# The last edge of each token by one-hot products instead of running maxima, in a fused vision-transformer kernel

## What was changed

The host now lays the edges out so that edge number j * 128 + p lies in partition p, column j. VectorE writes a one-hot row over 98 tokens for each edge (in four operations of 16 columns, into a tile that later holds expert weights), and a power of 4 for each edge by its place in the partition, in two columns for the two groups of partitions and two for the two halves of the tokens. At the end of slot 0, TensorE multiplies each column's 128 x 98 one-hot block by its 128 x 4 powers. At the start of slot 1, VectorE reads the exponent of each sum, which tells the highest edge of the group, and takes the maximum over the 64 columns and 2 groups. The gather of the attributes moves from the start of slot 2 to the middle of slot 1 on GpSimd. The making of the bias stays at the start of slot 2 on VectorE, and its turn on TensorE stays in slot 2.

```diff
@@ vector, before the slots
-            v.tensor_tensor(edge_key, edge_ok[:, 0], tok_no[:, 1:EJ + 1], ALU.mult).then_inc(edge_step, 1)
-            def edge_hits(first, end):
-                for j in range(first, end, 2):
-                    for a in range(2):
-                        v.tensor_scalar(edge_hit[:, a], tok_no16, edge_f[:, 1, j + a:j + a + 1],
-                                        edge_key[:, j + a:j + a + 1], ALU.is_equal, ALU.mult).then_inc(edge_step, 1)
-                    for a in range(2):
-                        v.tensor_tensor(edge_last16[:, a], edge_last16[:, a], edge_hit[:, a],
-                                        ALU.max).then_inc(edge_step, 1)
-            edge_hits(0, EJ // 4)
+            QJ = EJ // 4
+            for part in range(4):
+                js = slice(QJ * part, QJ * (part + 1))
+                v.tensor_tensor(edge_hot[:, js], edge_tok[:, js].rearrange("p (j o) -> p j o", o=1).to_broadcast(
+                    [P, QJ, HALF]), tok_no.rearrange("p (o n) -> p o n", o=1).to_broadcast([P, QJ, HALF]),
+                    ALU.is_equal).then_inc(hot_edges, 1)
+                if part == 0:
...
+                    for g in range(2):
+                        for c in range(2):
+                            v.tensor_scalar(edge_power[:, :, g, c], edge_half[:, c], powers[:, g:g + 1], None,
+                                            ALU.mult).then_inc(edge_step, 1)
@@ vector
-            def column_bias():
-                dve.wait_ge(edge_T, 2)
-                v.tensor_reduce(last[:, 0], ps[0:HALF, TURNED, 0:2 * P].rearrange("p (c e) -> p c e", c=2),
-                                AX_X, ALU.max).then_inc(edge_max, 1)
+            def last_edges():
+                dve.wait_ge(edge_T, 1)
+                v.tensor_scalar(edge_bits, ps[0:HALF, S1, 0:4 * EJ].bitcast(I32), 23, None,
+                                ALU.logical_shift_right).then_inc(edge_step, 1)
...
+                v.tensor_copy(edge_exp, edge_bits).then_inc(edge_step, 1)
...
+                v.scalar_tensor_tensor(edge_key, edge_exp, 0.0, order_no, ALU.is_gt, ALU.mult).then_inc(edge_step, 1)
...
+                v.tensor_tensor(edge_key, edge_key, edge_exp, ALU.add).then_inc(edge_step, 1)
...
+                v.tensor_reduce(last[:, 2], edge_key.rearrange("p (j c) -> p c j", c=2), AX_X, ALU.max).then_inc(
+                    edge_step, 1)
...
+                v.tensor_scalar(last[:, 0], last[:, 2], 0.5, None, ALU.mult).then_inc(edge_max, 1)
...
+            def column_bias():
                 dve.wait_ge(attr_in, 32)
@@ vector, slot
                 if t == 1:
-                    edge_hits(EJ // 4, EJ // 2)
+                    last_edges()
                 if t == 2:
-                    edge_hits(EJ // 2, EJ)
-                    edge_end()
                     column_bias()
@@ gpsimd, slot
-                if t == 2:
-                    edge_attributes()
                 if i6.live:
...
+                if t == 1:
+                    edge_attributes()
                 if i0.live:
@@ tensor
+            def edge_sums():
+                for j in range(EJ):
+                    if j % (EJ // 4) == 0:
+                        pe.wait_ge(hot_edges, 4 * j // EJ + 1)
+                    if j == 0:
+                        pe.wait_ge(edge_step, 14)
+                    last_ = mm(ps[0:HALF, S1, 4 * j:4 * (j + 1)], edge_hot[:, j],
+                               edge_power[:, j].rearrange("p g c -> p (g c)"), start=True, stop=True)
+                last_.then_inc(edge_T, 1)
             def edge_turn():
                 pe.wait_ge(xncols_ready, 2)
-                pe.wait_ge(edge_T, 1)
-                for c in range(2):
-                    last_ = tr(ps[0:HALF, TURNED, c * P:(c + 1) * P], edge_last[:, c * HALF:(c + 1) * HALF], ident[:])
-                last_.then_inc(edge_T, 1)
@@ tensor, end of a slot
+                    if s == 7 and t == 0:
+                        edge_sums()
```

More of the change, by code:

```diff
@@ L91, in strip, with vit_block @@
     return h // QUAD, slice(STRIP * (h % QUAD), STRIP * (h % QUAD) + ROW_END)
-def vit_block(nc, x, wtok, wqkv, wo, gw1, gw2, wexp, w2, b2, cols, rows, edges, attr, ebw, consts, tri,
+def vit_block(nc, x, wtok, wqkv, wo, gw1, gw2, wexp, w2, b2, cols, rows, edges, edge_c, attr, ebw, consts, tri,
               tokens, out):
@@ L145, in vit_block @@
         edge_ok = room1[:, 4 * EJ:8 * EJ].rearrange("p (a j) -> p a j", a=4)
[L146 to L152, removed]
+        edge_high = room1[:, 8 * EJ:9 * EJ]
+        edge_tok = room1[:, 9 * EJ:10 * EJ]
+        edge_half = room1[:, 10 * EJ:12 * EJ].rearrange("p (c j) -> p c j", c=2)
+        edge_power = room1[:, 12 * EJ:14 * EJ].bitcast(BF16).rearrange("p (j g c) -> p j g c", g=2, c=2)
+        edge_const = room1[:, 14 * EJ:18 * EJ + HALF + 2]
+        tok_no, powers, order_no = edge_const[:, 0:HALF], edge_const[:, HALF:HALF + 2], edge_const[0:HALF, HALF + 2:]
+        KEYS = 18 * EJ + HALF + 2
+        edge_bits = room1[0:HALF, KEYS:KEYS + 4 * EJ].bitcast(I32)
+        edge_exp = room1[0:HALF, KEYS + 4 * EJ:KEYS + 8 * EJ]
+        edge_key = room1[0:HALF, KEYS + 8 * EJ:KEYS + 12 * EJ]
+        assert KEYS + 12 * EJ <= WR * WW
+        edge_hot = w2_s[:].rearrange("p e d -> p (e d)")[:, 0:EJ * HALF // 2].bitcast(BF16).rearrange(
+            "p (j n) -> p j n", j=EJ)
         last = sb("last", [HALF, 3, 2])
@@ L237, in vit_block @@
         edge_step, edge_max, attr_in = sem("edge_step"), sem("edge_max"), sem("attr_in")
+        hot_edges = sem("hot_edges")
         edge_T, bias_T, bias_done = sem("edge_T"), sem("bias_T"), sem("bias_done")
@@ L324, in _ @@
             sp.dma_start(tokens_s[:], tokens).then_inc(tokens_in, 16)
-            sp.dma_start(plan_in[:], consts[:, P + 2 * NPAIR + N + 1:]).then_inc(steps_in, 16)
+            sp.dma_start(plan_in[:], consts[:, P + 2 * NPAIR:]).then_inc(steps_in, 16)
             def slot(t, it):
@@ L447, in _ @@
             act.dma_start(edge_i, edges).then_inc(c_edge, 16)
-            act.dma_start(tok_no, consts[:, P + 2 * NPAIR:P + 2 * NPAIR + N + 1]).then_inc(c_edge, 16)
+            act.dma_start(edge_const, edge_c).then_inc(c_edge, 16)
             act.dma_start(ebw_s[:], ebw[0:1, :].to_broadcast([HALF, 4 * H]).rearrange(
@@ L579, in _ @@
             v.tensor_copy(edge_f, edge_i).then_inc(edge_step, 1)
-            v.tensor_copy(tok_no16, tok_no[:, 0:N]).then_inc(edge_step, 1)
-            v.memset(edge_last16, 0.0).then_inc(edge_step, 1)
-            dve.wait_ge(edge_step, 3)
+            dve.wait_ge(edge_step, 1)
             for j in range(2):
                 v.tensor_scalar(edge_ok[:, j], edge_f[:, j], 0.0, None, ALU.is_ge).then_inc(edge_step, 1)
-            dve.wait_ge(edge_step, 5)
+            v.tensor_scalar(edge_high, edge_f[:, 1], float(HALF), None, ALU.is_ge).then_inc(edge_step, 1)
+            dve.wait_ge(edge_step, 4)
+            v.scalar_tensor_tensor(edge_tok, edge_high, -float(HALF), edge_f[:, 1], ALU.mult, ALU.add).then_inc(
+                edge_step, 1)
             for j in range(2):
@@ L588, in _ @@
                                        ALU.is_lt, ALU.mult).then_inc(edge_step, 1)
-            dve.wait_ge(edge_step, 7)
-            v.tensor_tensor(edge_ok[:, 0], edge_ok[:, 2], edge_ok[:, 3], ALU.mult).then_inc(edge_step, 1)
-            dve.wait_ge(edge_step, 8)
-            v.tensor_tensor(edge_key, edge_ok[:, 0], tok_no[:, 1:EJ + 1], ALU.mult).then_inc(edge_step, 1)
-            dve.wait_ge(edge_step, 9)
-            def edge_hits(first, end):
-                for j in range(first, end, 2):
-                    before = 9 + 2 * j
-                    for a in range(2):
-                        if j:
-                            dve.wait_ge(edge_step, before - 1 + a)
-                        v.tensor_scalar(edge_hit[:, a], tok_no16, edge_f[:, 1, j + a:j + a + 1],
-                                        edge_key[:, j + a:j + a + 1], ALU.is_equal, ALU.mult).then_inc(edge_step, 1)
-                    for a in range(2):
-                        dve.wait_ge(edge_step, before + 1 + a)
-                        v.tensor_tensor(edge_last16[:, a], edge_last16[:, a], edge_hit[:, a],
-                                        ALU.max).then_inc(edge_step, 1)
@@ L610, in edge_end @@
[L610 to L619, removed]
@@ L621, in _ @@
-            edge_hits(0, EJ // 4)
+            dve.wait_ge(edge_step, 5)
+            QJ = EJ // 4
[5 more added lines that the diff above has]
+                if part == 0:
+                    dve.wait_ge(edge_step, 7)
+                    v.tensor_tensor(edge_ok[:, 0], edge_ok[:, 2], edge_ok[:, 3], ALU.mult).then_inc(edge_step, 1)
+                    dve.wait_ge(edge_step, 8)
+                    v.tensor_tensor(edge_half[:, 1], edge_ok[:, 0], edge_high, ALU.mult).then_inc(edge_step, 1)
+                    dve.wait_ge(edge_step, 9)
+                    v.tensor_tensor(edge_half[:, 0], edge_ok[:, 0], edge_half[:, 1], ALU.subtract).then_inc(edge_step, 1)
```

(35 more changed lines are left out.)

## The computation

```python
def _edge_col_bias(edge_index, edge_attr, eb_w, eb_b, n):     # n = 196
    eb = edge_attr @ eb_w.T + eb_b
    src, tgt = (edge_index[0], edge_index[1])
    valid = (src >= 0) & (src < n) & (tgt >= 0) & (tgt < n)
    order = jnp.where(valid, jnp.arange(edge_index.shape[1]), -1)
    tgt_safe = jnp.where(valid, tgt, 0)
    last = jnp.full((n,), -1, dtype=order.dtype).at[tgt_safe].max(order)
    hit = last >= 0
    gathered = eb[jnp.maximum(last, 0)]
    return jnp.where(hit[:, None], gathered, 0.0)

h = tok(x)                                       # patch embedding, K = 768
h = h + attn(layernorm(h), col_bias)             # scores + col_bias.T[None, :, None, :]
h = h + ffn(layernorm(h))                        # two of eight experts for each token
```

## The kernel as it stood

| | |
|---|---|
| three runs | 1124.42, 1123.33 and 5675.75 us, median 1124.42 |
| profiled execution | 1129.74 us, span in the trace 1127.9 us |
| TensorE matmul busy | 1061.8 us (94%) |
| VectorE busy | 846.4 us (75%) |
| ScalarE busy | 696.7 us (62%) |
| GpSimd busy | 492.6 us (44%) |

### Profiler output for the unedited kernel

The page is one execution under the profiler, slowest core; times in us unless marked ns, Lnnn a source line. Parts: engine busy times, 40 slices in busy tenths (PEclk is TensorE's granted clock), DMA queues, the critical chain, the costliest instruction groups (busy, mean ns, idle before and its releaser), DMA issues.

```text
span 1127.9 us, 36265 instructions
## 1 busy us (share of the span) xinstructions
PE 1061.8 (94%) x11605; PEld 887.0 (79%) x11605; DVE 846.4 (75%) x3560; ACT 696.7 (62%) x1846; POOL 492.6 (44%) x909
## 2 busy tenths in 40 slices
PE   4399999999999999999999999999992999999997
PEld 3277788787787787887887877877751999999997
DVE  6646888888888888888888888888865566666665
ACT  1126666666666666666666666666651666666665
POOL 2112344444454454454454454454433444454444
PEclk9569999999999999999999999999975999999999
DMA  8111222332332232231221221221003788878884
GB/s 252 43 44 45 62 91 87 95 122 87 93 125 87 91 126 87 89 113 60 61 86 60 60 87 60 60 87 39 17 23 89 211 234 233 231 216 238 238 230 129
DMA packets 69785, 126.55 MB, mean 112 GB/s; under 512 B 12122, under 2 KB 36357, under 8 KB 69600
## 3 DMA queue, kind: packets, MB, share of 16 engines
q1 hardware_dynamic: 40992, 71.30, 20.7%
q10 hardware_dynamic: 18400, 33.21, 10.9%
q0 software_dynamic: 10208, 19.71, 5.3%
HBM read 100.63 MB, written 25.10 MB: 111 GB/s over the span
## 4 chain that ended last, share of the span: by engine, by line
PE 71%; DVE 16%; issue 6%; DVEq 4%; DMA 1%; POOL 1%; ACT 1%; SPq 0%; POOLq 0%; ACTq 0%
PE ps L936 18%; PE ps L896 12%; PE ps L910 9%; PE ps L998 4%; PE ps L1062 4%; DVE patches L847 4%; DVE patches L850 4%; DVE patches L859 3%; PE ps L1022 3%; DVE patches L856 3%; PE ps L1004 3%; PE ps L976 2%; PE ps L1018 2%; DVEq L843 2%; PE ps L1057 2%
## 5 line engine op out<-in xcount | busy, mean ns | idle before, releaser
L775 DVE TENSOR_REDUCE rowmax<-ps 98x4 f32<-98x784 f32 x256 | 248.6, 971 | 104.9 <-PE ps L936 104.6
L530 ACT ACTIVATE room<-ps 98x784 f32<-98x784 f32 x256 | 211.0, 824 | 122.2 <-PE ps L943 115.4
L936 PE MATMUL ps<-kside,qside 18*98 18x196 f32 x2048 | 237.3, 350 | 1.8 <-DVE kside L655 1.4
L943 PE MATMUL ps<-qside,kside 18*98 18x196 f32 x2048 | 234.2, 346 | 0.3 <-ACT room L530 0.3
L415 POOL DMA_INDIRECT xsort<-room,pos_i x128 | 128.7, 1005 | 198.0 <-DVE room L697 170.5
L557 ACT ACTIVATE room<-ps,room 128x128 f32<-128x128 f32 x500 | 142.9, 369 | 83.4 <-PE ps L1085 83.4
L936 PEld LDWEIGHTS ps<-kside,qside 18*98 18x98 f32 x2048 | 151.5, 162 | 40.5 <-issue 27.6
L439 POOL DMA_INDIRECT h_out<-patches,room x125 | 122.1, 977 | 138.0 <-DVE patches L859 132.8
L896 PE MATMUL ps<-patches,wtok_s 128*128 128x196 f32 x768 | 158.0, 344 | 9.0 <-DMA ident<-consts_in 8.5
L943 PEld LDWEIGHTS ps<-qside,kside 18*98 18x98 f32 x2048 | 149.7, 160 | 1.5 <-ACT room L530 1.0
L1096 PE MATMUL ps<-w_s,room 128*128 x1000 | 138.2, 281 | 1.1 <-ACT room L557 0.6
(11 more groups left out here) (150 smaller groups left out, 1944.1 us busy)
## 6 DMA issues: line engine op xcount, KB each, us to landing
patches<-x_in SPq DMA_DIRECT2D x64, 588.0 KB, 3.8
room<-wexp_in ACTq DMA_DIRECT2D x125, 258.0 KB
room<-xsort SPq DMA_DIRECT2D x125, 130.0 KB
w_s<-w_in SPq DMA_DIRECT2D x28, 256.0 KB, 4.0
b_s<-b_in SPq DMA_DIRECT2D x28, 128.0 KB, 4.3
xsort<-room,pos_i POOLq DMA_INDIRECT x128, 3.2
h_out<-patches,room POOLq DMA_INDIRECT x125
xsort<-filler SPq DMA_DIRECT2D x1, 1950.0 KB, 10.5
```

What stands on the lines that cost most here:

```text
L530: nc.scalar.activation(probs[:, h:h + 2].rearrange("p h c n -> p h (c n)"), ps[0:HALF, S2:S2 + 2, 0:2 * N], ACT.Exp, scale=float(HD) ** -0 ...
L775: v.tensor_reduce(rowmax[:, img.ring2].rearrange("p c h f -> p h c f")[:, 2 * p:2 * p + 2, :, ROW_MAX], ps[0:HALF, S1:S1 + 2, 0:2 * N].rea ...
L936: last_ = mm(ps[0:HALF, S1 + j, c * N:(c + 1) * N], qside[part, rows_.ring, g, half], kside[part, rows_.ring, g, :], start=True, stop=True)
L943: last_ = mm(ps[0:HALF, S2 + j, c * N:(c + 1) * N], kside[part, turned_.ring, g, half], qside[part, turned_.ring, g, :], start=True, stop= ...
```

## Measured

The edit saved 1.3% of the run time.

| | before | with the change |
|---|---|---|
| median | 1127.41 us (20 runs) | 1114.8 us (20 runs) |
| ratio to before | | 0.9869, 95% interval 0.9846 to 0.9892 |
| profiled execution | 1129.74 us, span 1127.9 us | 1115.97 us, span 1114.2 us |

The change makes the kernel 1.31% faster (1.08 to 1.54%). This is within the 2% that counts as the same here, and well clear of the noise. The ratio is taken over fast executions alone, so it is not the quotient of the two medians (0.9888), which also count slower ones. On the page of the changed kernel TensorE's second slice now stands at 7 tenths instead of 3, and little else moves. The rows by digit are tenths of busy time in 40 slices.

What follows compares the result with a forecast made beforehand. It took VectorE's chain of waits before the first scores as the bound: second embedding ending near 37, plus 2.3 us, gives scores near 39.3, about 12 us earlier, perhaps 1 more from the clock: 1111.5 us, range 1102 to 1118.

Steps and rivals of the forecast that it cites:

- the 39.3 forecast: Start of the first attention scores: second embedding ends near 37, plus some 2.3 us, about 12 us earlier than 51.62.
- The passes held the chain: First two slots: waits run through VectorE, 13.99 us from 29.19 on behind compare-and-max pairs; all 64 passes are removed.
- The four compares delay the statistics of slot 0 by 1.75 us: VectorE, slot 0: four compares of 1.9 us plus about 1.5 us of preparations; statistics begin near 17.5 instead of 15.75.
- The 64 products run from 18 to 25 us and put 4.5 to 5 us on the path: TensorE, ahead of slot 1's transposes: 64 small products, about 7 us from 0.109 us each, 4.5 to 5 on the path.
- The forecast's own case against the gain: The 64 products on TensorE cost 0.2 us each, which would leave 1118 us; slower was given 0.02.
- The rest of slot 1 keeps its length: After the products: slot 1 unchanged in length, so TensorE ends the second embedding near 37 instead of 32.4.
- The gather lands before TensorE is through with its second embedding: Decoding (six operations) and gather run beside slot 1's projections and should land before the second embedding ends, near 37.
- What stays is the turn of the bias and its two additions: Between the end of the second embedding and the first scores: some 2.3 us remain, giving scores near 39.3.
- The clock rises as much earlier as the scores, or a little more: TensorE's clock, 0.50 until near 78, rises 12 us earlier or a little more: nothing lost, perhaps 1 us gained.
- The rival: Denser slot 1 brings TensorE's full clock soon after the scores begin: another 10 us, 1101; over 2% faster, chance 0.1.

## Afterwards

### Why the prediction was right

The prediction said 1111.5 us in a range of 1102 to 1118; the median is 1114.8, a ratio of 0.9869 (0.9846 to 0.9892) to before. The kernel before then stood at 1124.42 us, the median of three runs; over 20 runs it is 1127.41, so the step between the medians is 12.6 us where 12.9 was forecast. The main cause of the measured outcome is the one it named: VectorE's passes of compare and maximum kept TensorE waiting ahead of the first attention scores, and with all 64 replaced by 64 small products on TensorE, the scores start 14.75 us earlier (51.62 to 36.87 us). Everything behind follows unchanged: from the first scores to the end of the first part it is 813.7 us before and 813.5 after.

The mechanism held; that the number came so near is partly luck. The terms ahead of the scores missed by 0.7 to 2.8 us and in part cancelled, the scores came 2.4 us sooner than the 39.3 forecast, and a second part that happened to take 1.2 us longer brought the traced span back to 13.7 us less.

- **The passes held the chain.** Shown. In the kernel before with the 48 passes of slots 1 and 2 (the second and third step of the pipeline) left out and nothing added, the scores came 9.9 us sooner, counted from the first embedding product, the span fell by 10.9 us, and the ratio to before was 0.9878 (0.9841 to 0.9915). The rest of the 14.75 us goes with the gather and the decoding that now run beside slot 1: with the gather alone put back into slot 2, 2.8 to 3.2 us of it were lost. The remaining 2 us were not taken apart.
- **The four compares delay the statistics of slot 0 by 1.75 us.** The number came out (2.0 us, 15.75 to 17.76), by luck. By the forecast's own terms, 7.7 and 1.5 us in place of 16 passes that took 6.6, it would have been 2.6. VectorE's work ahead of the statistics grew by some 0.7 us only, with compares of 1.7 us where 1.9 was estimated; the other 1.3 us is that the edge loads landed at 8.24 instead of 6.95. The delay did little harm either: the normalised rows were ready at 21.16, while TensorE was at its products until 22.2.
- **The 64 products run from 18 to 25 us and put 4.5 to 5 us on the path.** Too high in size, and mostly not on the path. The estimate took 0.109 us each from a float32 weight load with 32 columns. Measured are 0.085 us, 5.46 us together, and they start at 16.88, beside the last compares. So slot 1 starts at 22.20, 2.1 us later than before, and some 1.2 us of that is the later normalised rows; the products themselves cost about 1 us of their 5.46. Only what goes beyond lies on the path: made twice, they took 5.34 us more and the scores came 4.9 us later (5.9 counted from the first product). This term is mostly why the scores came sooner than forecast. The forecast's own case against the gain, products of 0.2 us each, did not come.
- **The rest of slot 1 keeps its length.** Nearly: from its transposes to the end of the second embedding it is 11.4 us instead of 12.3, because that embedding ran at the full clock, in 1.19 us instead of 1.94.
- **The gather lands before TensorE is through with its second embedding.** Wrong, by little. Taken from the kernel before it would have cost 2.21 us; it cost 4.88 us beside the writes that fill the sorting buffer, and 2.31 us when issued later, with those done. It came last, and TensorE waited 1.00 us for the bias. In a second trace of the changed kernel it took 3.6 us and TensorE did not wait.
- **What stays is the turn of the bias and its two additions, 2.3 us.** Right: 2.32 us (34.55 to 36.87).
- **The clock rises as much earlier as the scores, or a little more, worth perhaps 1 us.** The first half is right in the profiled execution: near 64.2 instead of 78.5, 27 us after the first scores in both. No further gain came of it. The second part of the kernel took 1.2 us longer, so the span fell by 13.7 and not 14.9; over eight traces that part varies by 1.7 us.
- **The rival: the denser slot 1 brings the full clock soon after the scores begin, 1101 us.** It did not happen in the traces taken, but its mechanism is real. With 16 products of constants in TensorE's three short waits ahead of the scores, the clock stayed at 1.00 and the kernel took 1103.9 us, a ratio of 0.9781 (0.9739 to 0.9823). In the changed kernel TensorE still idles 3.3, 1.0 and 1.4 us there. The changed kernel's shorter executions, near 1106 us with a mean clock of 0.968 to 0.977, suggest that it sometimes comes close; no trace shows one.

The Trainium skill, on the page "TensorE: Matmul & The Clock Gate", in the section "HAM oscillation — how this bites in real kernels", tells that waits for data between stretches of products let the clock fall again, so that the next stretch starts at the low rate. This case's traces agree in the main: 0.50 after the waits before the scores in five traces, 1.00 with the same waits filled in both kernels; in a sixth, of the changed kernel again, the clock was still 1.00 at the first scores and fell 1.8 us later.

### What to carry to other kernels

A side computation that runs on an idle-looking engine is not free when its result gates the first use of another engine: read the chain at that place, and price the piece called "issue" by the work that the engine behind it was doing. Where a change moves a start-up wait and leaves what follows alone, one fixed mark at the end of the unchanged stretch (here a copy that ran once) tells within 0.2 us whether the rest really moved as a block. A wait of TensorE can have two prices, its length and the low clock after it; a kernel with products of constants in the wait measures the second by itself (13.5 us of the trace here, beside the 14.75 us by which the change shortened the way to the scores).

### What was not expected of the hardware

- In five traces the granted clock was 0.50 for 26.5 to 27.5 us from the first scores on, in a sixth for 24 us, while TensorE was busy without a gap; it was 1.00 there in both kernels with the waits ahead filled.
- At the start of an execution the record shows 1.00 where the products do not run at it: in the first slot of the kernel before, twelve embedding products took 4.30 us, the pace of six in 2.01 us under 0.50, and later six took 1.02 us under 1.00. So there the durations tell the clock and the record does not.
- A small gather (two issues of 98 rows, counted from the second) landed in 2.2 to 2.4 us once the two large writes of some 1.9 MB each had landed. Issued at 27.05 us, with one of them landing at 30.4, it took 4.88 us; the DMA engines were 78% busy from 24 to 32 us.
